# Attention stage: another order of the projections, both head pairs in SBUF, low parts of s on Pool, and three PSUM banks for transposes and weighted sums

### What is the reference?

```python
qr = heads(sr @ Wq_r.T + bq_r)
qi = heads(si @ Wq_i.T + bq_i)
kr = heads(sr @ Wk_r.T + bk_r)
ki = heads(si @ Wk_i.T + bk_i)
vr = heads(sr @ Wv_r.T + bv_r)
vi = heads(si @ Wv_i.T + bv_i)
ar = jnp.einsum('bhnd,bhmd->bhnm', qr, kr) + jnp.einsum('bhnd,bhmd->bhnm', qi, ki)
ai = jnp.einsum('bhnd,bhmd->bhnm', qi, kr) - jnp.einsum('bhnd,bhmd->bhnm', qr, ki)
mag = jnp.sqrt(ar ** 2 + ai ** 2 + 1e-08) * HD ** (-0.5)
w = jax.nn.softmax(mag, axis=-1)
out_r = jnp.einsum('bhnm,bhmd->bhnd', w, vr)
out_i = jnp.einsum('bhnm,bhmd->bhnd', w, vi)
```

### What was edited?

K and Q are now projected for both pairs from the real half first, then for both from the imaginary half. For this `qs` and `kk` hold both pairs, and the weights are laid out in the new order. Pool takes the low parts of both halves of s; VectorE took those of the imaginary half before. The transposes go to banks 0, 1, 2, 0 of one tile of three banks, one behind each of the projections 1 to 4, and the four weighted sums go to banks 1, 2, 0, 1 of the same tile, two ahead of projection 6 and two behind projection 7. VectorE masks the first pair's scores in two halves, and reduces them behind the low part of projection 7. The number of PSUM banks stays eight.

```diff
@@ -360,7 +360,8 @@
...
     PROJ, QKB, VB = 12, 8, 4
-    NPROJ, NS, NAV = 3, 2, 2
+    NPROJ, NS = 3, 2
+    TURN_BANK, AV_BANK = (0, 1, 2, 0), (1, 2, 0, 1)
     Q16 = PAIRS * G * 2
@@ -375,8 +376,8 @@
...
         s_hi, s_lo = sb("s_hi", [P, SLOTS, N * P], F32R), sb("s_lo", [P, SLOTS, N * P], F32R)
-        qs = sb("qs", [P, 2, 2, G, P], F32R)
-        kk = sb("kk", [P, 2, 2, 2, G, P], F32R)
+        qs = sb("qs", [P, PAIRS, 2, 2, G, P], F32R)
+        kk = sb("kk", [P, PAIRS, 2, 2, 2, G, P], F32R)
         v_hi, v_lo = sb("v_hi", [P, G, HPP, 2, HD], F32R), sb("v_lo", [P, G, HPP, 2, HD], F32R)
@@ -395,8 +396,7 @@
         s_ps = ctx.enter_context(nc.psum_tensor("s_ps", [P, NS, 512], F32))
-        tr_ps = ctx.enter_context(nc.psum_tensor("wt_ps", [P, 512], F32))
-        av_ps = ctx.enter_context(nc.psum_tensor("av_ps", [P, NAV, 512], F32))
+        x_ps = ctx.enter_context(nc.psum_tensor("turn_av_ps", [P, 3, 512], F32))
         consts_in, eps_set = sem("att_consts_in"), sem("att_eps_set")
@@ -433,8 +433,11 @@
         def piece_of(i):
-            j, ri = i // 4, (i % 4) // 2
-            return 2 * j + ri if i < QKB else 4 + (i - QKB) // 2
+            return i // 2
+
+        def projection(i):
+
+            return (i % 4) // 2, i // 4, i % 2
         block = ctx.enter_context(nc.Block())
@@ -523,15 +526,15 @@
             def high_of_qk(k, i):
-                j, ri, is_q = i // 4, (i % 4) // 2, i % 2
+                j, ri, is_q = projection(i)
                 nth = k * PROJ + i
                 act.wait_ge(proj_done, nth + 1)
-                if i % 4 == 0 and (follows(k) or j):
-                    act.wait_ge(s_done, (2 * k + j) * G)
+                if i in (0, 2) and follows(k):
+                    act.wait_ge(s_done, (2 * k + j - 1) * G)
                 to = slice(ri * HD, (ri + 1) * HD)
...
                     head = (head_base + 2 * j + h)
-                    out = qs[to, 0, h] if is_q else kk[to, 0, h, 0]
+                    out = qs[to, j, 0, h] if is_q else kk[to, j, 0, h, 0]
                     ins = nc.scalar.activation(out.rearrange("p g x -> p (g x)"),
...
@@ -557,7 +560,7 @@
...
                     act.wait_ge(av_done, k * HPP)
-                nc.scalar.copy(wt_hi[:, 4 * grp:4 * grp + 4].rearrange("p q c -> p (q c)"), tr_ps[:]
+                nc.scalar.copy(wt_hi[:, 4 * grp:4 * grp + 4].rearrange("p q c -> p (q c)"), x_ps[:, TURN_BANK[grp]]
                                ).then_inc(wt_hi_made, 1)
...
@@ -581,15 +584,15 @@
                     high_of_qk(k, i)
-                    if i in (1, 5):
-                        turn_kr(k, i // 4)
-                    if not begins and i in (2, 3, 5, 6):
-                        high_of_wt(k - 1, (2, 3, 5, 6).index(i))
+                    if not begins and i in (1, 2, 3, 4):
+                        high_of_wt(k - 1, i - 1)
+                    if i in (1, 3):
+                        turn_kr(k, i // 2)
+                    if not begins and i in (5, 7):
+                        for h in range(i - 5, i - 3):
+                            attended_out(k - 1, p_before * HPP, h)
                     if begins and i < 4:
                         high_of_w(2 + i)
-                if not begins:
-                    for h in range(HPP):
-                        attended_out(k - 1, p_before * HPP, h)
                 high_of_v(k, QKB)
@@ -630,9 +633,11 @@
             nc.gpsimd.memset(eps[:], MAG_EPS / HD).then_inc(eps_set, 1)
-            def low_of_s(k, dt):
-                pool.wait_ge(s_hi_made, k * SLOTS + dt + 1)
-                low_part(nc.gpsimd, grouped(s_lo[:, dt]), by_group(s_raw[:, dt]), grouped(s_hi[:, dt])).then_inc(sr_lo_made, 1)
+            def low_of_s(k, ri):
+                for slot in range(ri * DT, (ri + 1) * DT):
+                    pool.wait_ge(s_hi_made, k * SLOTS + slot + 1)
+                    low_part(nc.gpsimd, grouped(s_lo[:, slot]), by_group(s_raw[:, slot]),
+                             grouped(s_hi[:, slot])).then_inc(si_lo_made if ri else sr_lo_made, 1)
             def spread(k, grp):
@@ -655,13 +660,14 @@
                 if not ends:
-                    for dt in range(DT):
-                        low_of_s(k + 1, dt)
+                    low_of_s(k + 1, 0)
                 for grp in range(4):
                     spread(k, grp)
-
-            for dt in range(DT):
-                low_of_s(0, dt)
+                if not ends:
+                    low_of_s(k + 1, 1)
+
+            low_of_s(0, 0)
+            low_of_s(0, 1)
             pool.wait_ge(consts_in, 64)
@@ -681,19 +687,14 @@
                 low_part(nc.vector, w_lo[:, i], w_stage[:, i % 2], w_hi[:, i]).then_inc(w_lo_made, 1)
-            def low_of_s(k, dt):
-                dve.wait_ge(s_hi_made, k * SLOTS + DT + dt + 1)
-                low_part(nc.vector, grouped(s_lo[:, DT + dt]), by_group(s_raw[:, DT + dt]),
-                         grouped(s_hi[:, DT + dt])).then_inc(si_lo_made, 1)
-
             def low_of_qk(k, i):
-                j, ri, is_q = i // 4, (i % 4) // 2, i % 2
+                j, ri, is_q = projection(i)
                 dve.wait_ge(hi_made, k * PROJ + i + 1)
...
                     head = head_base + 2 * j + h
-                    hi, lo = (qs[to, part, h] if is_q else kk[to, part, h, 0] for part in range(2))
+                    hi, lo = (qs[to, j, part, h] if is_q else kk[to, j, part, h, 0] for part in range(2))
                     ins = nc.vector.scalar_tensor_tensor(
@@ -702,9 +703,9 @@
             def turn_ki(k, j):
-                dve.wait_ge(lo_made, k * PROJ + 4 * j + 3)
-                nc.vector.tensor_scalar(kk[0:HD, :, :, 1].rearrange("p l h g x -> p (l h) (g x)"),
-                                        kk[HD:P, :, :, 0].rearrange("p l h g x -> p (l h) (g x)").bitcast(F32),
+                dve.wait_ge(lo_made, k * PROJ + 2 * j + 5)
+                nc.vector.tensor_scalar(kk[0:HD, j, :, :, 1].rearrange("p l h g x -> p (l h) (g x)"),
+                                        kk[HD:P, j, :, :, 0].rearrange("p l h g x -> p (l h) (g x)").bitcast(F32),
                                         -1.0, None, ALU.mult).then_inc(ki_turned, 1)
@@ -717,17 +718,21 @@
...
                 hi, lo = (t[:, 4 * grp:4 * grp + 4].rearrange("p q c -> p (q c)") for t in (wt_hi, wt_lo))
-                low_part(nc.vector, lo, tr_ps[:], hi).then_inc(wt_lo_made, 1)
-
-            def masked(k, j):
-
-                for g in range(G):
+                low_part(nc.vector, lo, x_ps[:, TURN_BANK[grp]], hi).then_inc(wt_lo_made, 1)
+
+            def masked(k, j, gs):
+
+                if j == 1:
+                    dve.wait_ge(reduced, 2 * k + 1)
+                for g in gs:
                     nth = (2 * k + j) * G + g
...
                                             ALU.mult).then_inc(s_masked, 1)
+
+            def reduce(k, j):
                 dve.wait_ge(s_masked, (2 * k + j + 1) * G)
@@ -761,30 +766,26 @@
                                         ALU.mult).then_inc(wts_made, 1)
-            def body(k, begins=False, ends=False):
-                for i in range(3):
+            def body(k, begins=False):
+                for i in range(4):
                     low_of_qk(k, i)
...
                         low_of_w(2 + i)
+                    elif i:
+                        low_of_wt(k - 1, i - 1)
+                low_of_qk(k, 4)
                 turn_ki(k, 0)
                 if not begins:
-                    low_of_wt(k - 1, 0)
-                low_of_qk(k, 3)
-                if begins:
-                    low_of_w(5)
-                if not begins:
-                    low_of_wt(k - 1, 1)
-                masked(k, 0)
-                low_of_qk(k, 4)
+                    low_of_wt(k - 1, 3)
                 low_of_qk(k, 5)
-                if not begins:
-                    low_of_wt(k - 1, 2)
+                masked(k, 0, (0, 1))
                 low_of_qk(k, 6)
+                masked(k, 0, (2, 3))
                 turn_ki(k, 1)
-                if not begins:
-                    low_of_wt(k - 1, 3)
                 low_of_qk(k, 7)
-                masked(k, 1)
+                reduce(k, 0)
+                masked(k, 1, range(G))
+                reduce(k, 1)
                 magnitude2(k)
@@ -792,24 +793,17 @@
...
                 low_of_v(k, QKB + 3)
-                if not ends:
-                    for dt in range(DT):
-                        low_of_s(k + 1, dt)
             for i in range(2):
                 low_of_w(i)
-                if i == 1:
-                    for dt in range(DT):
-                        low_of_s(0, dt)
             dve.wait_ge(consts_in, 64)
...
             head_base = HPP
-            with dve.Fori(0, BT - 1) as c:
+            with dve.Fori(0, BT) as c:
                 body(block_of(1, c))
-            body(LAST, ends=True)
             for grp in range(4):
@@ -831,13 +825,13 @@
             def project(k, i):
-                j, ri, is_q = i // 4, (i % 4) // 2, i % 2
```

(62 more changed lines are left out.)

### What did one profiled run look like?

How to read it: one execution, slowest core, us unless ns; L and a number is a source line. 1 busy time by engine, 2 the same in 40 slices (tenths; PEclk the granted TensorE clock), 3 DMA queues, 4 the chain that set the end, 5 groups by cost and what they waited for, 6 DMA issues and landing times. The chain is left out here.

```text
span 3497.9 us, 46223 instructions
## 1 busy us (share of the span) xinstructions
PE 3145.2 (90%) x14800; PEld 2583.3 (74%) x14800; DVE 1442.2 (41%) x1646; ACT 1441.2 (41%) x2247; POOL 1264.6 (36%) x914
## 2 busy tenths in 40 slices
PE   8999999999999999978989889896999999448777
PEld 7888888878888888857878778785777777325555
DVE  1014432010024331036676666664322121499994
ACT  3234545232235454235555455553322221245443
POOL 4444444444444444422112321220600200276671
PEclk9999999999999999989999999997999999768889
DMA  4332334332333333342222222222421310220100
GB/s 147 97 108 94 101 115 164 127 106 96 99 105 96 107 119 123 121 133 61 51 57 72 66 67 48 60 48 76 118 72 60 105 51 30 106 79 28 54 30 7
DMA packets 225831, 297.77 MB, mean 85 GB/s; under 512 B 20176, under 2 KB 122960, under 8 KB 223568
## 3 DMA queue, kind: packets, MB, share of 16 engines
q1 hardware_dynamic: 209744, 260.89, 24.6%
q10 hardware_dynamic: 14976, 35.66, 2.7%
q0 software_dynamic: 1024, 0.07, 0.1%
HBM read 244.11 MB, written 52.43 MB: 85 GB/s over the span
## 5 line engine op out<-in xcount | busy, mean ns | idle before, releaser
L45 POOL TENSOR_TENSOR w_lo<-w_raw,w_hi 128x512 fp32r<-128x512 f32 x548 | 715.4, 1308 | 801.5 <-ACT w_hi L181 801.4
L181 ACT CAST w_hi<-w_raw 128x512 fp32r<-128x512 f32 x548 | 339.3, 623 | 852.5 <-PE enc_mm L40 834.6
L38 PE MATMUL enc_mm<-x_hi,w_hi 128*128 128x512 f32 x1664 | 651.3, 391 | 20.7 <-DVE x_lo L45 20.1
L39 PE MATMUL enc_mm<-x_lo,w_hi 128*128 128x512 f32 x1664 | 649.0, 390 | 0.0
L40 PE MATMUL enc_mm<-x_hi,w_lo 128*128 128x512 f32 x1664 | 648.8, 390 | 0.0
L38 PEld LDWEIGHTS enc_mm<-x_hi,w_hi 128*128 128x128 f32 x1664 | 313.4, 188 | 87.4 <-DVE x_lo L45 20.5
L39 PEld LDWEIGHTS enc_mm<-x_lo,w_hi 128*128 128x128 f32 x1664 | 313.5, 188 | 66.1 <-issue 1.0
L40 PEld LDWEIGHTS enc_mm<-x_hi,w_lo 128*128 128x128 f32 x1664 | 313.4, 188 | 65.3
L45 POOL TENSOR_TENSOR s_lo<-s_raw,s_hi 128x512 fp32r<-128x512 f32 x64 | 80.8, 1298 | 634.7 <-ACT s_hi L522 634.7
L38 PE MATMUL proj_ps<-s_hi,wq_hi 128*128 128x512 f32 x512 | 217.3, 424 | 18.2 <-DMA att_ident<-ident 18.2
L38 PE MATMUL ri_ps<-wi_hi,at_hi 128*128 128x512 f32 x512 | 203.2, 397 | 13.7 <-DVE at_lo L1126 13.7
(11 more groups left out here) (206 smaller groups left out, 6304.1 us busy)
## 6 DMA issues: line engine op xcount, KB each, us to landing
w_raw<-w_enc SPq DMA_DIRECT2D x548, 256.0 KB, 2.6
s_raw<-s_both SPq DMA_DIRECT2D x128, 256.0 KB, 3.8
s_both<-s_out ACTq DMA_DIRECT2D x64, 256.0 KB, 2.2
attended<-o_sb SPq DMA_DIRECT2D x128, 128.0 KB, 2.3
o_raw<-attended SPq DMA_DIRECT2D x128, 128.0 KB, 2.6
mixed<-ri_out ACTq DMA_DIRECT2D x32, 512.0 KB, 2.6
states<-mixed SPq DMA_DIRECT2D x8, 2048.0 KB, 7.9
pre_i<-xT SPq DMA_DIRECT2D x8, 1024.0 KB, 9.9
```

Of the source, the lines that this page charges most:

```text
L38: nc.tensor.matmul(out, w_hi, x_hi, start=start, stop=False, **more)
L39: nc.tensor.matmul(out, w_hi, x_lo, start=False, stop=False, **more)
L45: return engine.tensor_tensor(lo, full, hi.bitcast(F32), ALU.subtract)
L181: nc.scalar.copy(w_hi[:, ch], w_raw[:, ch]).then_inc(w_hi_made, 1)
```

### How long did it take before?

| | |
|---|---|
| time, median of 3 runs | 3504.32 us (3504.14 to 3504.58) |
| profiled execution: time, span | 3499.75 us, 3497.9 us |
| TensorE busy (matmul) | 3145.2 us, 90% |
| VectorE busy | 1442.2 us, 41% |
| ScalarE busy | 1441.2 us, 41% |
| Pool busy | 1264.6 us, 36% |
| mean granted TensorE clock | 0.952 |

### Faster or slower?

Faster: a run takes 2.8% less time than it did.

The changed kernel takes 3407.41 us (median of 4 runs, 3404.11 to 3410.6), against 3504.45 us for the kernel before beside it (4 runs, 3504.14 to 3507.15). The ratio is 0.9721, with a 95% interval of 0.9705 to 0.9738: 97 us faster.

What follows compares the result with a forecast made beforehand. TensorE was taken to bound the attention stage, working about 89 of every 100 us. Per block, gaps fall 3.5 us and 1.3 us of clock return: 15 x 4.8 = 72 us, plus 4 us tail, 76 us: 3428 us, range 3408 to 3450.

Steps and rivals of the forecast that it cites:

- The wait goes: Attention blocks: TensorE's wait before the transposes for their one PSUM bank, 5.5 us per block, vanishes with banks 0, 1, 2, 0.
- The two new gaps: Before the second scores: 1.5 us for a score bank and 0.5 us for the last low part, 2 us per block.
- The clock: Attention blocks: of the 2 us that half-clock matmuls cost per block, 1.3 us come back.
- The tail: Behind the last block, where four transposes followed each other through one bank: about 4 us gained.
- Pool: Low parts of the imaginary half of s, about 5 us per block, move from VectorE to Pool and should cost nothing.
- The danger named: Pool's longer queue makes weights or low parts of s over 5 us late per block: about 3515 us; chance of slower 0.02.
- The sum: Whole kernel: fifteen blocks give 15 x 4.8 = 72 us, the tail about 4 us, 76 us in all.

### Why was the prediction right in its mechanism and low in its sizes?

**The main cause.** TensorE bounds the attention stage, and its transposes waited for their only PSUM bank: a bank could be written again only when VectorE had taken the low part of the transpose before. That wait cost 78.1 us between 1540 and 2340 us; in the changed kernel it is 0.8 us. With this bank changed alone, in the old order, the kernel took 3429.3 us of 3502.6 us. Four transposes that stand one projection apart and go to three banks find their bank free. The 97 us are this wait, less the 1.75 us per block that came up before the scores, plus the half clock that the wait had brought. With only a gap of 3.9 us per block added to the changed kernel, the time went back from 3407 to 3492 us, of 3504 us before. The Trainium skill, "PSUM — Partial Sum Buffer", section "PSUM bank collisions raise a hardware error", says that two engines must not be in one bank and the same partitions at once; by it the rest of a bank that is still being read would be no remedy, and only another bank is. The four transposes fill the whole bank (4 x 128 of its 512 columns), so here they have to wait for both readings anyway, for the data's sake. No run here shows such a collision.

**The wait goes: right.** The prediction said that 5.5 us of waiting per block would vanish and about 2 us would come up in VectorE's queue before the second scores. Per block it was 5.6 us that vanished (88.2 us in the stage, less 4.6 us in its tail, over 15), and 1.75 us that came (16.9 us for the score bank and 9.4 us for the last low part, behind the first block, over 15). The forecast had its 5.5 us from 77.3 us over 14 blocks; 4.6 us of these lay in the tail, and 72.7 us over the 13 blocks ahead of it are 5.6 us. The two new gaps were foreseen with their causes: the last low part (0.5 us expected, 0.67 us measured) and the score bank behind the reduction of the first pair (1.5 us expected, 1.17 us measured).

**The clock: too small.** The step that failed is the return of the low clock. The prediction reckoned that matmuls at half clock cost 2 us per block, rightly, but let only 1.3 us of them come back, and gave no row for that share. Nearly all came back: the period fell by 5.76 us, the gaps by 3.8 us (3.5 us forecast), so 1.9 us are the clock, 0.6 us per block or 10 us in all above the forecast. The granted clock was 1.00 in six of seven windows of the stage after, where it had been 0.95 to 0.98. The new gaps are short (0.67 and 1.17 us, with scores at work between them), and only once in the stage did the clock fall behind one. With the banks changed alone, in the old order, one gap of 2.0 us per block stood before the first scores, and the clock was 0.97 to 0.98 in the profiled execution. With the new order and one bank, four gaps of 0.6 to 1.2 us made 3.0 us per block, and the clock was 1.00. So in the blocks the half clock did not follow the sum of the gaps. It came behind single gaps of 1.9 us and more, though not behind each of them; what decides between them no run shows. The clock has two levels in these rows, 2.4 GHz and 1.2 GHz: 0.23 us from start to start, and 0.43 us behind the added gap. The Trainium skill, "TensorE: Matmul & The Clock Gate", Part 1, gives 215.7 and 426.7 ns between starts of matmuls of 512 columns, back to back, at these two levels. The trace agrees at the lower one; at the upper one its starts lie 0.23 us apart, somewhat more than the page gives.

**The tail: too small.** Behind the last block the prediction gave 4 us; it was 9.1 us. There four transposes followed each other through one bank with gaps of 1.65, 1.49 and 1.49 us, 4.6 us in all. The forecast counted these gaps and not what followed them: TensorE's clock was 0.72 in these 22 us, so that the weighted sums too ran at half clock. With three banks one gap of 0.78 us is left and the clock is 1.00. So 3.8 us of the 9.1 us are gaps, and the rest is nearly all the clock. TensorE's work in the tail, before and then after:

```profile
2404.90:2426.70 21.80, 16.40 (x94) 15.58 (x92) 4.71 (x9) 6.17 (x10) 4.07 (x4) 0.72 0.15 36
```

```profile
2320.60:2334.10 13.50, 10.97 (x94) 10.50 (x93) 4.57 (x9) 5.99 (x11) 4.07 (x4) 1.00 0.18 43
```

It is busy for 16.4 us there before and for 11.0 us after, with the same instructions; the clock is the third number from the end. In the changed kernel with one transpose bank the stretch from the last block to the mixing stage took 41.1 us again (41.2 before, 32.1 after).

**Pool: right.** The low parts of the imaginary half of s were expected to cost nothing there. With them back on VectorE the changed kernel took 3406.81 us, 0.6 us from the 3407.41 us with them on Pool: they brought nothing either. The danger named, Pool's longer queue making the weights late, did not come: its low parts of the real half, its four weight tiles and its low parts of the imaginary half followed each other without idle time and were done 14 us after they began, and TensorE never waited for Pool.

**The sum.** Forecast were 15 x 4.8 + 4 = 76 us and 3428 us, with 3408 us as the low end. Measured were 15 x 5.76 + 9.1 = 95.5 us, and 3407.41 us, 0.6 us below that end. Of the 19.5 us between the two sums some 10 us are the clock in the blocks, 5 us the tail and 4.5 us the gaps (they fell by 3.8 us per block, forecast were 3.5 us). The larger part of both misses is one thing: what the clock gives back when a long gap goes.

**What the prediction did not say: two remedies for one wait.** It credited the banks with the gain. Alone, in the old order, they gave 73 us (3502.6 to 3429.3 us). The new order alone, with one bank, gave 66 us (3436.9 us), because with a projection between every two transposes the bank was nearly free in time: two waits of about 0.6 us per block were left of 5.6 us. Together they gave 97 us and not 139 us. What only the order gives is the later first scores (the 2.0 us gap before them is gone, and with it the half clock that followed it in 11 of 15 blocks of the profiled execution; two of the four runs with the banks alone were 8 us faster than it, at a higher clock); what only the banks give is the last 0.6 us at each of two transposes, and the tail. How the order's 66 us divide between the distance of the transposes, the real-first order of the projections and the new order of VectorE's masks and reductions was not tried.

### What carries over to other kernels?

When a gap of TensorE goes, look in the trace for half-clock matmuls behind it, and where they are, count them as part of the gap, in the steady stage and in the tail: here a gap of 3.9 us cost 5.6 us. Before pricing a new bank for a product that waits for its bank, ask what else would free the old one in time, and where the wait moves: ahead of the scores it was hidden by the wait that went. Moving work off an engine pays only where that work ends a wait of the bounding engine: 5 us per block moved from VectorE to Pool changed the time by 0.6 us.

### What did the runs show of the hardware that was not expected?

Several short gaps cost no more than fewer and longer ones of a smaller sum. The changed kernel with one transpose bank waited for more time (43.4 us from 1580 to 2325 us) than the old order with three banks (34.1 us), and yet its clock was 1.00 against 0.97 to 0.98, and its period was no longer (50.48 against 50.63 us), in the profiled executions. This is not a rule that holds for every spacing: three gaps of 1.5 to 1.65 us close together, in the tail, brought the clock to 0.72. The same gap did not always have the same effect. In the kernel before, the clock did not fall behind the longest gap of the block shown (3.49 us before 1818.63 us) but behind the next one (1.92 us), at about 1834 us. Two blocks earlier it fell behind the longer gap (3.47 us before 1709.89 us; clock 0.66 from 1710 to 1715 us). Over the 15 blocks it fell with the longer gap in nine and with the shorter in six, once in each block; in the kernel with the added gap it fell at that gap in all 15. Why it fell here and not there stays open.

Pool's weight tiles became shorter by the change, which moved no path. The median of the `wbd` instructions was 1495 ns in the kernel before and 1050 ns after; with the low parts of the imaginary half back on VectorE it was 1493 ns again, and with the banks changed alone 1495 ns. Of the four of a block it is the last three, which run while VectorE works on those low parts; the first, which begins 0.8 us ahead of them, takes 1050 ns, and so do all four behind the last block, where there are none. The Trainium skill, "GPSIMD Engine Reference", section "Specifications", says that Pool shares its SBUF interfaces with VectorE and meets contention from VectorE instructions with two SBUF inputs; these low parts are such, and the trace agrees. Duration in ns as shortest/median/longest, before and then after:

```profile
L643 POOL TENSOR_TENSOR wbd<-att_mask,wts x64: 1042/1495/1522, 1586.7 to 2408.7; 128x512 f32<-128x512 f32 x64
```

```profile
L648 POOL TENSOR_TENSOR wbd<-att_mask,wts x64: 1042/1050/1053, 1588.8 to 2324.5; 128x512 f32<-128x512 f32 x64
```
